# Twenty subtractions of weights' low parts: from GpSimd to VectorE

**Profiler page.** The page is one execution under the profiler, slowest core; times in us unless marked ns, Lnnn a source line. Parts: engine busy times, 40 slices in busy tenths (PEclk is TensorE's granted clock), DMA queues, the critical chain, the costliest instruction groups (busy, mean ns, idle before and its releaser), DMA issues.

```text
span 2096.2 us, 40450 instructions
## 1 busy us (share of the span) xinstructions
PE 2001.8 (96%) x15011; PEld 1591.9 (76%) x15011; DVE 1514.8 (72%) x1548; ACT 1064.3 (51%) x1266; POOL 137.5 (7%) x47
## 2 busy tenths in 40 slices
PE   5999999999999999999999999999999999982977
PEld 4787777787777877777877778777778777752965
DVE  5677777777777777777777777777777777787676
ACT  2455555555555555555555555555555555543530
POOL 8000000000000000000000000000000000004751
PEclk8999999999999999999999999999999999996978
DMA  4544544445444454444545444454444544354220
GB/s 155 132 113 111 130 105 112 103 110 130 110 113 102 105 130 110 119 102 103 126 110 126 102 109 114 110 130 104 113 104 110 130 110 113 81 158 162 81 80 10
DMA packets 111654, 234.74 MB, mean 112 GB/s; under 512 B 20065, under 2 KB 21761, under 8 KB 104321
## 3 DMA queue, kind: packets, MB, share of 16 engines
q1 hardware_dynamic: 111618, 234.29, 44.8%
HBM read 77.95 MB, written 0.54 MB: 37 GB/s over the span
## 4 chain that ended last, share of the span: by engine, by line
PE 92%; DVE 6%; issue 1%; DMA 1%; ACT 0%; SPq 0%; DVEq 0%; ACTq 0%
PE ps L587 26%; PE ps L590 26%; PE ps L617 19%; PE ps L629 17%; PE ps L806 1%; PE ps L862 1%; DVE arena_r L1305 1%; PE ps L784 1%; DMA arena<-in_wq 1%; PE ps L894 1%; PE ps L578 0%; DVE route L1353 0%; DVE route L1354 0%; DVE early L1269 0%; DVE early_r L1119 0%
## 5 line engine op out<-in xcount | busy, mean ns | idle before, releaser
L1140 DVE TENSOR_TENSOR arena<-arena 128x1024 f32<-128x1024 f32 x392 | 480.5, 1226 | 388.3 <-ACT arena L923 367.6
L923 ACT ACTIVATE arena<-ps 128x1024 f32<-128x1024 f32 x392 | 381.0, 1025 | 468.2 <-PE ps L617 387.3
L1140 DVE TENSOR_TENSOR arena<-arena,probs_high 128x1024 f32<-128x1024 f32 x392 | 480.2, 1225 | 56.8 <-ACT probs_high L923 31.9
L617 PEld LDWEIGHTS ps<-q_stack,k_stack 97*128 97x128 f32 x3136 | 421.4, 190 | 66.4 <-issue 41.2
L617 PE MATMUL ps<-q_stack,k_stack 97*128 97x256 f32 x3136 | 450.4, 286 | 0.8 <-ACT arena L923 0.8
L923 ACT ACTIVATE probs_high<-ps 128x1024 f32<-128x1024 f32 x392 | 379.9, 1024 | 114.9 <-DVE arena L1140 78.9
L590 PE MATMUL ps<-ctx_high,w_split 128*128 128x512 f32 x1568 | 394.6, 394 | 0.6 <-DVE k_split L1125 0.6
L587 PE MATMUL ps<-w_split,ctx_high 128*128 128x512 f32 x1568 | 392.8, 392 | 0.0
L590 PEld LDWEIGHTS ps<-ctx_high,w_split 128*128 128x128 f32 x1568 | 283.2, 190 | 51.6 <-DVE k_split L1125 0.8
L587 PEld LDWEIGHTS ps<-w_split,ctx_high 128*128 128x128 f32 x1568 | 281.7, 189 | 50.7
L930 ACT ACTIVATE k_split<-ps,small 128x512 fp32r<-128x512 f32 x196 | 135.4, 691 | 260.9 <-PE ps L590 260.9
(11 more groups left out here) (211 smaller groups left out, 892.4 us busy)
## 6 DMA issues: line engine op xcount, KB each, us to landing
k_stack<-k_split SPq DMA_DIRECT2D x1176, 128.0 KB, 2.5
staging<-in_ctx SPq DMA_DIRECT2D x49, 1024.0 KB, 5.7
wup<-in_wup SPq DMA_DIRECT2D x1, 4096.0 KB, 15.0
wgate<-in_wgate SPq DMA_DIRECT2D x1, 4096.0 KB, 13.9
wdown<-in_wdown SPq DMA_DIRECT2D x1, 4096.0 KB, 24.3
wup<-in_wproj SPq DMA_DIRECT2D x2, 2048.0 KB, 10.2
wgate<-in_wproj SPq DMA_DIRECT2D x1, 2048.0 KB, 7.9
oproj<-in_oproj SPq DMA_DIRECT2D x1, 2048.0 KB, 13.5
```

Of the source, the lines that this page charges most:

```text
L617: mm = pe.matmul(ps[:, 2 * (s % 2) + j // 2, (j % 2) * T:(j % 2 + 1) * T], stk[0:STACK, HG * g + j, kt * P:(kt + 1) * P], q_stk[0:STACK, H ...
L923: act.activation(probs(s), ps[:, 2 * (s % 2):2 * (s % 2) + 2, :], ACT.Exp, scale=SCALE).then_inc(exp_done, 1)
L1140: v.tensor_tensor(acc[:, HG * g:HG * (g + 1), :], acc[:, HG * g:HG * (g + 1), :], probs(s), ALU.add).then_inc(summed, 1)
```

**Old kernel.**

| what | value |
|---|---|
| median of three runs | 2099.45 us |
| the profiled execution: its own time, its span | 2097.91 us, 2096.2 us |
| 1888 to 1940 us (norms, scan): TensorE, VectorE, GpSimd busy; granted clock | 16.62, 39.94, 21.48 us; 0.61 |
| 1940 to 1958 us (first hidden blocks) | 16.67, 14.27, 14.16 us; 1.00 |
| 1958 to 2009 us (rest of the MLP) | 45.38, 29.75, 32.80 us; 0.98 |
| 2009 to 2026 us (norm, logits) | 8.60, 10.66, 8.51 us; 0.50 |
| 2026 to 2052 us (routing, three projections) | 19.67, 25.37, 17.92 us; 0.83 |
| 2052 to 2097 us (three projections, attention, output) | 36.27, 24.39, 0.62 us; 0.88 |
| VectorE L1239, 128x2, two instructions | mean 3638 ns |
| VectorE L1269, 128x255, four; L1273, the same size, four | mean 2050 ns; 472 ns |
| VectorE L1297, 128x512, two; L1295, the same size, two | mean 2676 ns; 684 ns |
| VectorE L1251, 128x512, two; L1313, the same operation, two | mean 2805 ns; 692 ns |
| VectorE L1305, 128x256, sixteen; L1290, the same operation, four | mean 2277 ns; 420 ns |
| GpSimd L521, the subtractions: 128x2048 x12, 128x4096 x4 | means 4654 to 4683 ns, 8922 to 9044 ns |

**Computes.**

```python
x = x + _L0_xattn_ref(_layernorm(x), ctx_1024, ctx_1024, ...)
x = x + _L0_attn_ref(_layernorm(x), ...)
x = x + _L0_ffn_ref(_layernorm(x), ...)

# in _L0_attn_ref
y = _rmsnorm(x, norm_w)
...                                   # y_conv (3 taps), y_ssm (a scan over the tokens)
x = x + y_conv + y_ssm
z = _rmsnorm(x, mlp_norm_w)
h = jax.nn.silu(z @ w_gate + b_gate) * (z @ w_up + b_up)        # 512 -> 2048
return x + h @ w_down + b_down

# in _L0_ffn_ref
rw = _gating(hidden_states, sim_matrix, gates)                  # weights of 16 experts for each token
q = jnp.einsum('bte,bted->btd', rw, jnp.einsum('btc,ecd->bted', hidden_states, q_proj))
...                                   # k, v likewise; causal attention of width 64
mixed = attn[:, :, None, :] * rw[..., None]
return jnp.einsum('bted,edc->btc', mixed, o_proj)
```

**Patch.** GpSimd's sixteen subtractions are taken out of its program, and twenty are written into VectorE's: the twelve of the MLP's chunks as they were, the four of the expert weights in two halves each (128x2048 instead of 128x4096), so that TensorE waits for 2 instead of 1 there. GpSimd keeps its addition and its mask.

```diff
@@ -516,38 +516,14 @@
                 split(again, (0, 1))
 
 
-            def lo_part(name, lo, w, hi, n=1):
-                pool.wait_ge(hi_done[name], n)
-                pool.tensor_tensor(lo, w, hi.bitcast(F32), ALU.subtract).then_inc(lo_done[name], 1)
-
-            def up_lo(ch):
-                lo_part("wup", chunk(wup_r, ch), chunk(wup, ch), chunk(up_hi[ch // 2], ch % 2), ch + 1)
-
-            def gate_lo(ch):
-                lo_part("wgate", chunk(wgate_r, ch), chunk(wgate, ch), gate_hi[:, ch % 2], ch + 1)
-
-            def down_lo(ch):
-                lo_part("wdown", down_chunk(wdown_r, ch), down_chunk(wdown, ch), down_hi[:, ch % 2], ch + 1)
-
             pool.memset(before[:, :, :], 1.0).then_inc(before_set, 1)
             pool.wait_ge(before_set, 1)
             pool.affine_select(out=before[:, :, :], in_=before[:, :, :], compare_op=ALU.is_ge, fill=0.0, base=-1,
                                pattern=[[1, EXPERTS], [-1, EXPERTS]], channel_multiplier=0).then_inc(before_set, 1)
-            up_lo(0)
-            up_lo(1)
 
             pool.wait_ge(zT_copied, 1)
             pool.wait_ge(scanned, CT)
             pool.tensor_tensor(zT, zT, state, ALU.add).then_inc(state_added, 1)
-            for ch in range(CHUNKS):
-                if ch >= 2:
-                    up_lo(ch)
-                gate_lo(ch)
-                down_lo(ch)
-            for w, name in enumerate(("wq_e", "wk_e", "wv_e")):
-                lo_part(name, wproj_lo[w], wproj[w], wproj_hi[w], 2)
-            lo_part("oproj", oproj_lo, oproj[:, :, :], oproj_hi)
-
             pool.wait_ge(escores_scaled, 1)
             pool.affine_select(out=sc, in_=sc, compare_op=ALU.is_ge, fill=LOWEST, base=0,
                                pattern=[[P, QT], [-1, T]], channel_multiplier=1).then_inc(masked, 1)
@@ -843,7 +819,7 @@
             for w, name in enumerate(("wq_e", "wk_e", "wv_e")):
                 pe.wait_ge(z3_hi_done, 1)
                 pe.wait_ge(hi_done[name], 2)
-                pe.wait_ge(lo_done[name], 1)
+                pe.wait_ge(lo_done[name], 2)
                 for t in range(QT):
                     i = w * QT + t
                     if i >= 3:
@@ -884,7 +860,7 @@
                                       mixed[:, t, e * P:(e + 1) * P], ident[:, :])
                 mm.then_inc(mixed_turned, 1)
             pe.wait_ge(hi_done["oproj"], 1)
-            pe.wait_ge(lo_done["oproj"], 1)
+            pe.wait_ge(lo_done["oproj"], 2)
             for t in range(QT):
                 pe.wait_ge(mix_hi_done, t + 1)
                 for i, (m, w) in enumerate(((mix_hi, oproj_hi), (mix_hi, oproj_lo), (mix_lo, oproj_hi))):
@@ -1230,6 +1206,27 @@
                 v.wait_ge(x1_made, 2 * QT)
 
 
+            def lo_part(name, lo, w, hi, n):
+                v.wait_ge(hi_done[name], n)
+                v.tensor_tensor(lo, w, hi.bitcast(F32), ALU.subtract).then_inc(lo_done[name], 1)
+
+            def up_lo(ch):
+                lo_part("wup", chunk(wup_r, ch), chunk(wup, ch), chunk(up_hi[ch // 2], ch % 2), ch + 1)
+
+            def gate_lo(ch):
+                lo_part("wgate", chunk(wgate_r, ch), chunk(wgate, ch), gate_hi[:, ch % 2], ch + 1)
+
+            def down_lo(ch):
+                lo_part("wdown", down_chunk(wdown_r, ch), down_chunk(wdown, ch), down_hi[:, ch % 2], ch + 1)
+
+            def expert_lo(w, half):
+                lo_part(("wq_e", "wk_e", "wv_e")[w], chunk(wproj_lo[w], half), chunk(wproj[w], half),
+                        chunk(wproj_hi[w], half), half + 1)
+
+            def oproj_lo_part(half):
+                part = slice(half * ET // 2, (half + 1) * ET // 2)
+                lo_part("oproj", oproj_lo[:, part, :], oproj[:, part, :], oproj_hi[:, part, :], 1)
+
             def norm_tokens(src, dst, rooted, ready):
 
                 for t in range(QT):
@@ -1255,6 +1252,7 @@
             chained(v.reciprocal(sumsq[:, :], sumsq[:, :]))
             for t in range(QT):
                 v.tensor_scalar(y0[:, t, :], z[:, t, :], sumsq[:, t:t + 1], None, ALU.mult).then_inc(y0_ready, 1)
+            up_lo(0)
 
             v.wait_ge(yT_copied, 1)
             for c in range(CT):
@@ -1277,6 +1275,8 @@
                 v.wait_ge(right_added, c + 1)
                 v.tensor_tensor(xinT[:, c, :], zT[:, c, :], conv[:, c, :], ALU.add).then_inc(xin_ready, 1)
 
+            gate_lo(0)
+
             v.wait_ge(sums_made, 1)
             v.tensor_scalar(rinv, ps[:, 0, 0:T], 1.0 / D, RMS_EPS, ALU.mult, ALU.add).then_inc(msq_ready, 1)
             v.wait_ge(msq_rooted, 1)
@@ -1295,6 +1295,7 @@
                 chained(v.tensor_tensor(x1[:, t, :], x1[:, t, :], ps[:, 2 + t, :], ALU.add))
             for t in range(QT):
                 chained(v.tensor_tensor(x1[:, t, :], x1[:, t, :], rows[:, 1, :], ALU.add))
+            down_lo(0)
             for f in range(FT):
                 v.wait_ge(gate_done, f + 1)
                 v.scalar_tensor_tensor(hT[:, f % H_RING, :], ps[:, 4 + f % 2, T:2 * T], par("b_up")[:, f:f + 1],
@@ -1304,10 +1305,19 @@
                     v.wait_ge(down_used, f - H_RING + 1)
                 v.tensor_tensor(h_lo[:, f % H_RING, :], hT[:, f % H_RING, :], h_hi[:, f % H_RING, :].bitcast(F32),
                                 ALU.subtract).then_inc(h_lo_done, 1)
+                if f in (0, CF, CF + 2):
+                    up_lo((0, CF, CF + 2).index(f) + 1)
+                if f in (1, CF + 1, 2 * CF + 1):
+                    gate_lo(f // CF + 1)
+                if f in (2, 2 * CF, 3 * CF):
+                    down_lo(f // CF + 1 if f == 2 else f // CF)
+                if f in (FT - 3, FT - 1):
+                    expert_lo(0, (f - FT + 3) // 2)
             for t in range(QT):
                 v.wait_ge(down_done, t + 1)
                 chained(v.tensor_tensor(x2[:, t, :], ps[:, 6 + t, :], x1[:, t, :], ALU.add))
             norm_tokens(x2, z3, 2, z3_ready)
+            expert_lo(1, 0)
 
             for t in range(QT):
                 chained(v.tensor_tensor_reduce(result[:, t, :], z3[:, t, :], z3[:, t, :], 1.0, 0.0, ALU.mult, ALU.add,
@@ -1323,6 +1333,7 @@
 
             v.wait_ge(z3_hi_done, 1)
             v.tensor_tensor(z3_lo, z3T, z3_hi.bitcast(F32), ALU.subtract).then_inc(z3_lo_done, 1)
+            expert_lo(1, 1)
             logits, gated, active, weights = (route[:, i] for i in range(4))
             chosen = route[:, 6]
             v.wait_ge(logits_made, 1)
@@ -1376,6 +1387,10 @@
                     v.wait_ge(proj_used, i + 1)
                     v.tensor_reduce(qkv[:, w, t, :], weighted[:, i % 2, :].rearrange("p (e d) -> p d e", e=EXPERTS), AX_X,
                                     ALU.add).then_inc(qkv_ready, 1)
+                    if i < 2:
+                        expert_lo(2, i)
+                    elif i < 4:
+                        oproj_lo_part(i - 2)
             v.wait_ge(pr_ready, QT)
             chained(v.reciprocal(fewcol[:, 7, :], fewcol[:, 5, :]))
             v.wait_ge(attended, 1)
```

**Outcome.** Change in run time: -1.4%.

The kernel takes 2069.73 us after the change, the median of four runs (2067.70 to 2071.86), against 2099.3 us before (four runs, 2099.15 to 2099.46). The ratio is 0.9861, with a 95% interval from 0.9849 to 0.9872: 29.6 us less. The profiled execution took 2067.7 us, the shortest of the four, with a span of 2066.0 us.

What follows compares the result with a forecast made beforehand. No engine is saturated; a chain of short VectorE, ScalarE and TensorE steps bounds the last 209 us. Gains 12.6 + 1.5 + 7.0 + 2.9 - 2.1 + 6.3 = 28.2, with clock 29.4 us, give 2070 us, range 2062 to 2079.

Steps and rivals of the forecast that it cites:

- The reading of the long steps: VectorE in the last 209 us: long durations, such as 9.00 and 8.85 us, are holds by GpSimd's two-input instructions.
- The holds removed before the first hidden block: Up to the first hidden block: 18.4 us of holds go, other work keeps 2.4 and 3.4, 12.6 gained.
- The MLP loop: Hidden blocks, paced by TensorE at 4.26 us each: gains 1.5 us at the start and 7.0 at the end.
- The second norm: Second norm, behind the MLP: gains 2.9 us.
- one misplaced subtraction: Piece before the sums of squares delays ScalarE's square root and the copy queued behind it: 2.1 us lost.
- The routing holds: Routing: 17.5 us of holds count only as far as TensorE stood idle before 2051.18, 6.3 us.
- the clock: A steadier clock may add 0 to 3 us; about 1.2 us was counted.
- Twenty subtractions: Added to VectorE, 128x2048 each: about 2.3 us apiece, 46 us in all, most falling into waits.
- The strongest way to the other side: Long durations are the steps' own; four uncovered pieces add 4 x 2.3 us, about 2109 us; slower by over 0.2%: 0.03.

**Why the prediction was right, with two terms mis-sized.**

The measured gain, 29.6 us, has one main cause: VectorE steps with both inputs in SBUF, and small tensor_scalar steps from SBUF to SBUF, had stood still while GpSimd ran a subtraction, and GpSimd no longer runs any. In the traces two routing steps of 32 elements a partition went from 9.00 and 8.85 us to 0.19 us each, the low part of a hidden block from 2277 to 425 ns in the mean, and a tensor_scalar of 128x2 from 4.26 and 3.04 us to 0.18. Two runs show it as a cause. With forty idle subtractions put on GpSimd, for which nobody waits before the very end, the kernel took 2111.97 us instead of 2069.73; with memsets in their place, which only write (96 us of GpSimd's time instead of 114), it took 2072.72 us. The Trainium skill says this under "SBUF — State Buffer", section "Who interferes with whom": a VectorE instruction with two SBUF inputs contends with a GpSimd instruction that reads SBUF, not with one that only writes it. The traces agree: beside memsets the two-input step kept 426 ns, beside the idle subtractions it took 1226, and a step with one input in PSUM kept 0.48 us there. That the low parts are ready earlier is not the cause: before the change none of TensorE's waits ended with one of GpSimd's.

- **The reading of the long steps.** The forecast said of four of them that they end within 0.1 us of a subtraction that began just before. That holds for the two routing steps. The 6.80 us step began 2.4 us after its subtraction and ended 0.3 us behind it, the 4.92 us step ended 0.5 us behind: most of the step's own time (0.42 and 0.69 us) comes after the hold. The conclusion stands.
- **The holds removed before the first hidden block, 12.6 us forecast of 18.4 that the steps shrink.** The traces show 12.7. Taking off what GpSimd's remaining addition, ScalarE's table load and TensorE's first products keep for themselves was the step that mattered; the sum of the shrunken steps would have been 6 us too high.
- **The MLP loop, 0 inside, 1.5 at its start, 7.0 at its end.** Measured 0.0, 0.9 and 6.6. VectorE's low-part steps had been 2.3 us in the mean, yet with 4.26 us a block TensorE set the pace both times. The start was over-sized by 0.6 us: TensorE had been idle for only 1.3 of its 19.0 us. At the end one of the new subtractions ends 0.6 us later than the wait that it was put into.
- **The second norm, 2.9, and 2.1 lost to one misplaced subtraction.** Measured 2.86 and 1.91. The subtraction stood ahead of the sums of squares, and ScalarE has the square root in front of a copy that TensorE waits for. Moved behind that point, the copy started 0.02 us behind TensorE's transposes and the stretch was 6.73 us instead of 8.65; that kernel took 2067.52 us, which the spread of the runs does not separate from 2069.73.
- **The routing holds, 17.5 us, worth only 6.3, with 1.2 more for the clock.** The 6.3 us is right: TensorE had stood idle for 6.33 us, and now has no pause. The clock's term was mis-sized: the stretch gained 9.74 us, so 3.4 and not 1.2 came from matmuls that ran faster. Before the change, the granted clock was 0.50, the lower of its two levels, for nearly four us behind the pause (us; busy time of PE, PEld, DVE, ACT, POOL; granted clock; DMA share, GB/s):

```profile
2045.00:2051.20 6.20, 0.02 (x1) 0.03 (x1) 5.99 (x7) 0.00 (x0) 3.94 (x1) 0.77 0.00 1
2051.20:2055.00 3.80, 3.80 (x9) 3.03 (x10) 3.77 (x3) 0.00 (x0) 0.00 (x0) 0.50 0.00 0
2055.00:2059.00 4.00, 4.00 (x18) 3.23 (x18) 3.97 (x3) 0.00 (x0) 0.00 (x0) 0.98 0.00 0
```

  The 48 matmuls behind the pause took 13.07 us, where twelve take 2.75 us at the full clock, so by estimate this second slow stretch cost 2.1 us; with the pause back (the experts' subtractions on GpSimd again) the clock was 0.50 there again for 3.9 us and the 48 took 13.04 us. The other 1.3 us lie in the 72 matmuls ahead of the pause: the clock of 0.50 behind the logits lasted about 2.8 us in the kernel after, 5.5 before. That part may be chance: with the misplaced subtraction moved it lasted about 4.8 us, and without any subtraction 5.7, in one execution each.
- **Twenty subtractions, 46 us, hidden in waits but for two.** Without any of them the kernel took 2067.12 us, 2.6 less by the medians, with overlapping intervals; the two places that the trace names are 0.6 and 1.9 us shorter.
- **The strongest way to the other side,** that the long durations were the steps' own, fell with the first trace.

The terms add up to 28.2 forecast without the clock and 29.4 with it; the traces show 30.9 for the tail and 30.2 between the spans, the medians 29.6. That 29.4 meets 29.6 so closely is in part luck: the clock's term was 2.2 us too small, the two of the MLP 1.0 too large, and the profiled execution is 2.0 us shorter than the median. By parts, moving the experts' four subtractions was worth 16.6 us: with these four back on GpSimd the kernel took 2086.36 us. The MLP's twelve were worth the other 13.1.

**What to carry to other kernels.**

A tiny VectorE instruction with a huge duration can be a victim: look in GpSimd's timeline for an instruction that runs beside it and ends just before it, by no more than the step's usual length, and move that one, above all when VectorE does it in half the time. Count of each hold only what the next wait leaves of it (here 17.5 us of holds were worth under 10). When work is moved into an engine's waits, check who waits for the step behind it: a place is free if the piece ends before the wait would have, or if the step after it releases nobody.

**What the runs showed of the hardware.**

- A hold lasts until the GpSimd instruction ends. Idle subtractions of 128x1024 held a step of 128x32 for 2.3 us, the experts' subtractions of 128x4096 for 9.0 us. So smaller pieces on GpSimd make a single hold shorter; whether they would make the sum of the holds smaller was not tried, since the run with the small ones (2111.97 us) gave GpSimd more work than it had before.
- It goes both ways, as far as one run shows: the idle subtractions on GpSimd, all of one shape, took 2340 ns at least and 4335 ns at most; one of 4.26 us fell beside a VectorE subtraction of 4.41.
- What is held depends on where the inputs lie. This excerpt of VectorE's timeline before the change has GpSimd's subtraction from 1952.49 to 1957.29 us over both lines:

```profile
1952.74 0.47 DVE L1300 SCALAR_TENSOR_TENSOR arena<-ps,small,x_sb 128x256 f32<-128x256 f32 x1
1953.70 3.88 DVE L1305 TENSOR_TENSOR arena_r<-arena,arena_r 128x256 fp32r<-128x256 f32 x1 [0.48 <-ACT arena_r L1038]
```

  The first, with one input in PSUM, runs in its usual time; the second takes 3.5 us more than its usual 0.42.
- A tensor_scalar from SBUF to SBUF is held although it has one input: 3.04 us for 128x2 beside a subtraction, 958 instead of 545 ns for 128x512 beside memsets.
- TensorE's clock took back part of what an earlier start gave, in one execution. The windows of the kernel after, and of the one with the subtraction placed later (us; busy time of PE, PEld, DVE, ACT, POOL with instructions; granted clock; DMA share, GB/s):

```profile
1992.00:2005.20 13.20, 5.52 (x25) 5.12 (x25) 10.58 (x20) 5.56 (x7) 0.00 (x0) 0.59 0.64 237
2005.20:2019.00 13.80, 13.80 (x56) 11.30 (x56) 13.15 (x25) 7.36 (x4) 0.00 (x0) 0.90 0.00 1
```

```profile
1992.50:2003.50 11.00, 5.51 (x25) 5.11 (x25) 10.22 (x20) 5.43 (x7) 0.00 (x0) 0.60 0.73 280
2003.50:2018.00 14.50, 14.50 (x55) 11.74 (x55) 13.40 (x25) 7.36 (x4) 0.00 (x0) 0.83 0.00 1
```

  In both, TensorE is busy for 5.5 us of the norm and logits, at a mean granted clock of 0.6 (1.0 is 2.4 GHz, its upper level, and 0.5 is 1.2 GHz, its lower one), and then has no pause. In the second the full clock came later: 0.83 against 0.90 in the first stretch behind the logits. Without the subtractions the same 120 matmuls took 30.04 us. What decides when the clock rises is left open; one execution of each was profiled.
